# New instruction orders, a new split of the outer products and ScalarE's Tanh in the middle and the scans of a fused attention and state-space kernel

## The chip, the cores and the metric

The kernel runs on the 8 cores of one Trainium2 chip. Each core takes 2 of the 16 batches and works alone; the cores exchange nothing. The time is the device time of the slowest core in microseconds (us). A core has five engines with a queue each: TensorE (PE; PEld is its weight load), VectorE (DVE), ScalarE (ACT), GpSimd (POOL) and SyncE (SP). An engine works its queue in order; engines wait for each other on semaphores.

## The reference

Two layers, each added to its input, for x of 16 x 128 x 128. The first is a graph attention in four rounds:

```python
for t in range(4):
    xc = x_ctx * mask
    x_joint = concat([x_loc, xc, lin(x_loc, w_pl) * lin(xc, w_pc)])
    q, k, v = lin(x_joint, w_q), lin(x_joint, w_k) * f(cmd), lin(x_joint, w_v) * f(cmd)
    edge = leaky(sum_i where(adj == i, q @ w1[i] + k @ w2[i], 0))
    prob = softmax(where(adj > 0, edge, -9e15))
    x_ctx = lin(concat([xc, prob @ v]), w_mu)
x = x + lin(concat([x_loc, x_ctx]), w_cb)
```

The second is a state-space layer with 256 channels and 16 states, whose recurrence is clipped:

```python
xr, gate = split(x @ W_in.T)
xc = silu(causal_conv4(xr + t_emb) + b_conv)
xn = layernorm(xc) * ln_g + ln_b
Bm, Cm, dt = split(xn @ W_xproj.T)
Ad = 1 + 0.01 * tanh(dt @ W_dt.T + b_dt) * (-tanh(A_log))
Bd = Bm * minimum(norm(xn), 1)
h = clip(h * Ad + Bd * xn, -10, 10)      # over 128 steps
y = sum_n Ct * h + D * xn
x = x + (y * silu(gate)) @ W_out.T
```

## The kernel before

`build_program` writes out by hand what each engine does, one function per engine, with a semaphore for each step; the order of calls there is the order in the queue. There is no scheduler. `b` is one of the core's two batches, `u` a unit.

**Front (to about 53 us).** Attention, eight slots (four rounds by two batches).

**Middle.** For each batch: convolution into a PSUM bank (`condition`, `convolve`), SiLU (XS), moments (`spread`, `moments`, `variance`), normalized input XN, projections PRJ, step size `th` by Tanh on ScalarE, decay `adec`, its reciprocal `ia`, transposed by TensorE (`turn_decay`) and multiplied up by a short scan (`inv`, 48 x 128). `inv` turned back (`turn_products`) gives BT (input weights), `at` (growth) and CT (output weights). `inv` is also split into three bf16 parts (p1, the remainder `rest`, p2, Y3), with which the clip's bounds are made. TRI is the triangle matrix scaled by the capped norm (`cap_root` on GpSimd). `first_factors` and `first_states` make the first column of the states. `gate` and its SiLU make GATE. SiLU of batch 0's convolution is made with Tanh (`silu_product`); that of batch 1 and both gates use ScalarE's Silu.

**Scans.** 256 channels by 16 states are 32 groups of 128 rows; four groups are a unit, so 8 units per batch, 16 in all (`UPB`, `UNITS`). One unit goes: an outer product E of XN and BT (512 wide, `outer`), made on VectorE, GpSimd or ScalarE (`e_engine`; on ScalarE by sixteen parts, one per state); TensorE's `upper(u)`: four matmuls TRI,E (eight passes) and one with Y3, into a bank; ScalarE copies it to HI (the upper bound); TensorE's `lower(u)` turns the bank into the lower bound; VectorE's `scan(u)` of the bank and HI to V, on the path of all; GpSimd's `weighted(u)` multiplies V by the output weights CR (VectorE for the last); TensorE's `collect(u)` sums over states into y. `side` tables hang the small steps of batch 1's preparation, the skip part (XD), the linear part (MT, XQ) and the output weights (`rows_of_bc`, `weights_everywhere`) between the units. Banks rotate by four, V by `NV` = 4. At the end `gate` makes Z, `project_out` projects, `result` adds the input and SyncE stores. `stay_warm` runs matmuls on zeros (`idle`), `WARM` says how many at each of six places.

The queue on TensorE in the scans before, which sets where `collect` stands:

```python
for u in range(UNITS):
    upper(u)
    if u >= 1:
        lower(u - 1)
    if u in side:
        side[u]()
    if u >= 4:
        collect(u - 4)
```

Of the kernel before, what the change touches and what calls it, by code (L numbers as in the profile page):

```python
# [21 lines left out]
P = 128  # L22
# [6 lines left out]
OC = 2  # L29
# [18 lines left out]
XS_GAIN = (2, 1)  # L48
MAGIC = 1597463007.0
ROOT_STEPS = 3  # L50
NV = 4
WARM = (8, 3, 2, 2, 2, 8)
ACT_UNITS = 11
# [32 lines left out]
def build_program(nc, xT, adj, w128, mask, rows, ind, bits, small, w16, out):  # L86
    with ExitStack() as ctx:
# [90 lines left out]
        TH = sb("TH", [P, DI])  # L178
# [7 lines left out]
        rest = sb("rest", [IROWS, B, S])  # L186
# [8 lines left out]
        at = sb("at", [P, B, NST])  # L195
# [16 lines left out]
        def row(name, a=0, b=None):  # L212
# [15 lines left out]
            conv_product conv_tanh gate_product xs_ready gate_ready stats_ready moments_ready centred  # L228
# [23 lines left out]
        def e_engine(u):  # L252

            if u >= ACT_UNITS:
                return "act"
            return "dve" if u in (1, 2, 8, 9, 10) else "pool"
# [3 lines left out]
        def wait_e(eng, u):  # L260
            k = e_engine(u)
            if k == "act":
                eng.wait_ge(s["e_act_ready"], NST)
            elif k == "pool":
                eng.wait_ge(s["e_pool_ready"], E_ORDER[k].index(u) + 2)
            else:
                eng.wait_ge(s["e_dve_ready"], E_ORDER[k].index(u) + 1)
# [30 lines left out]
        def _(pe):  # L298
# [223 lines left out]
            def upper(u):  # L522

                k = u % NBANKS
                if u >= NBANKS:
                    pe.wait_ge(s["v_ready"], u - NBANKS + 1)
                elif u < B:
                    pe.wait_ge(s["gate_ready"], u + 1)
# [4 lines left out]
                for g in range(GU):  # L533
                    if u == 0 and g == 0:
                        pe.wait_ge(s["e_pool_ready"], 1)
                    elif u == 0 and g == GU // 2:
                        wait_e(pe, u)
                    mm(bank[k][:, g * S:(g + 1) * S], E[:, u, g * P:(g + 1) * P], TRI[:, u // UPB, :], g == 0, False)
# [14 lines left out]
            def collect(u):  # L553
# [34 lines left out]
            def first_factors(b):  # L588

                pe.wait_ge(s["first_rows_ready"], 2 * (b + 1))  # L590
                pe.wait_ge(s["tri_ready"], b + 1)
                mm(bank[6 + b][:, 192:193], FIRST[:, b, 0, :], TRI[0:1, b, 0:1])
                mm(bank[6 + b][:, 193:195], FIRST[:, b, 1, :], SIGNS).then_inc(s["first_product"], 1)
# [21 lines left out]
            def project_out(b, c):  # L615
# [3 lines left out]
                if c == OC - 1:  # L619
# [38 lines left out]
            for u in range(UNITS):
# [5 lines left out]
                if u >= 4:  # L664
                    collect(u - 4)
            lower(UNITS - 1)
            for c in range(OC):
                project_out(0, c)
            for u in range(UNITS - 4, UNITS):
                collect(u)  # L670
            for c in range(OC):
                project_out(B - 1, c)

        @block.vector
        def _(v):
# [224 lines left out]
            def running_sums(b):  # L900

# [468 lines left out]
```

## Time and profile before

| what | value |
|---|---|
| median of 3 runs (lowest to highest) | 114.94 us (114.67 to 115.65) |
| the profiled execution | 114.21 us |
| its span, slowest core (core 2) | 112.4 us |
| spans of the eight cores | 109.7 to 112.4 us |
| busy: TensorE, VectorE, GpSimd, ScalarE | 98.0, 71.9, 36.4, 36.3 us |
| instructions | 1975 |

Times in the text are microseconds from the start of that span. The span leaves out 1.81 us of the execution. Busy times say little here, since no engine is busy all through the scans; what an instruction waited for is read from the timeline, which names the releaser of the idle time in front of it in brackets. Neighbouring instructions of one form are merged in a row; its duration runs from the first one's start to the last one's end.

### The profile page before, as it was taken

The numbers are of one execution on the slowest core, as the hardware profiler recorded it, in microseconds if no ns is written. First come the engines' busy times: TensorE is split into PE (matmuls) and PEld (weight loads), VectorE is DVE, ScalarE is ACT, GpSimd is POOL, SyncE is SP. The second block draws the span as 40 slices with busy tenths as digits, with TensorE's granted clock in tenths as the row PEclk, the third lists the DMA queues.
The fourth block names the chain that finished last, engine by engine and source line by source line (L and its number), as shares of the span: only waits on it lengthen the run. The fifth ranks groups of instructions, "written<-read, shape, count | busy, mean of one in ns | idle before, by whom it ended". The sixth has DMA issues, their size and how long they took to land.

```text
span 112.4 us, 1975 instructions; the slowest of 8 cores (109.7 to 112.4 us)
## 1 busy us (share of the span) xinstructions
PE 98.0 (87%) x733; PEld 72.5 (65%) x733; DVE 71.9 (64%) x190; ACT 36.3 (32%) x104; POOL 36.4 (32%) x54
## 2 busy tenths in 40 slices
PE   6996999799999999999989979934959994999961
PEld 2543897678878879786867648823736672675631
DVE  5402431768769778765637788989097996176781
ACT  5030001233433332422674035600252984123200
POOL 2000101000192000000204924299942786247640
PEclk9999999999999999999999999998599999999998
DMA  3799950000000000000000000000000000000001
GB/s 42 147 258 290 296 208 13 0 6 3 0 0 0 6 3 0 0 0 6 0 0 0 0 0 0 6 3 0 0 0 0 0 9 0 0 0 0 0 6 47
DMA packets 1948, 3.79 MB, mean 34 GB/s; under 512 B 241, under 2 KB 1154, under 8 KB 1938
## 3 DMA queue, kind: packets, MB, share of 16 engines
q1 hardware_dynamic: 1440, 3.21, 10.6%
q10 hardware_dynamic: 498, 0.44, 1.2%
q8 instruction: 6, 0.10, 0.3%
q14 instruction: 4, 0.03, 0.1%
HBM read 3.52 MB, written 0.13 MB: 33 GB/s over the span
## 4 chain that ended last, share of the span: by engine, by line
PE 67%; DVE 11%; DMA 8%; issue 6%; POOL 3%; ACT 2%; ACTq 0%; DVEq 0%; POOLq 0%
PE banks L300 65%; DMA ADJ<-adj 8%; DVE V L989 2%; POOL E L274 2%; DVE ES L760 1%; DVE TRI L680 1%; POOL HI L279 1%; DVE UCUT L680 1%; PE banks L399 1%; DVE HI L279 1%; ACT L1071 1%; PE banks L493 1%; DVE NM L680 1%; DVE E L274 1%; ACT JUNK L1071 0%
## 5 line engine op out<-in xcount | busy, mean ns | idle before, releaser
L989 DVE TENSOR_TENSOR_SCAN V<-banks,HI 128x512 f32<-128x512 f32 x16 | 19.2, 1212 | 7.2 <-PE banks L300 7.2
L279 POOL TENSOR_TENSOR HI<-V,CR 128x512 f32<-128x512 f32 x15 | 19.7, 1323 | 11.2 <-DVE V L989 11.1
L300 PE MATMUL banks<-TRI,E 128*128 128x128 f32 x128 | 19.2, 295 | 0.2 <-DVE E L274 0.2
L300 PEld LDWEIGHTS banks<-TRI,E 128*128 128x128 f32 x128 | 16.5, 200 | 3.1 <-issue 2.7
L1071 ACT ACTIVATE HI<-banks 128x508 f32<-128x508 f32 x16 | 9.5, 594 | 26.4 <-PE banks L300 26.3
L300 PE MATMUL banks<-idle 128*128 128x512 bf16 x25 | 10.0, 547 | 1.0 <-DVE idle L685 1.0
L300 PE MATMUL banks<-HI,W 128*32 128x128 f32 x128 | 6.7, 286 | 4.4 <-POOL HI L279 4.3
L300 PE MATMUL banks<-Y,BITS 128*128 128x512 bf16 x32 | 10.2, 395 | 0.1
L760 DVE TENSOR_REDUCE ES<-banks 128x128 f32<-128x512 f32 x8 | 5.5, 691 | 6.0 <-PE banks L300 6.0
L300 PE MATMUL banks<-XC,W 128*128 128x128 f32 x44 | 9.3, 294 | 0.0
L1237 POOL TENSOR_TENSOR root<-root_of,consts 128x1 f32<-128x1 f32 x2 | 1.1, 563 | 23.2 <-DVE root_of L680 23.2
L300 PEld LDWEIGHTS banks<-HI,W 128*32 128x32 f32 x128 | 2.6, 108 | 8.3 <-POOL HI L279 4.7
L300 PEld LDWEIGHTS banks<-XC,W 128*128 128x128 f32 x44 | 6.9, 198 | 0.1
L274 POOL TENSOR_TENSOR E<-XN,BT 128x512 f32<-128x512 f32 (+1 forms) x7 | 6.5, 942 | 1.6 <-DVE BT L677 1.6
L1071 ACT ACTIVATE PT<-banks 128x128 f32<-128x128 f32 x8 | 2.2, 278 | 12.1 <-PE banks L399 12.1
L300 PEld LDWEIGHTS banks<-idle 128*128 128x128 bf16 x25 | 3.0, 135 | 4.6 <-issue 2.9
L1071 ACT ACTIVATE E<-XN,BT 128x160 f32<-128x160 f32 x16 | 5.5, 416 | 0.0
L300 PE MATMUL banks<-XT,W 128*128 128x128 f32 (+1 forms) x22 | 5.1, 314 | 0.0
L683 DVE SCALAR_TENSOR_TENSOR PP<-banks,W,PL 128x128 f32<-128x128 f32 x8 | 2.8, 350 | 3.0 <-PE banks L300 2.9
L1071 ACT ACTIVATE VT<-banks,pvb,pv 128x128 f32<-128x128 f32 x8 | 3.6, 453 | 3.1 <-PE banks L300 3.1
L1071 ACT ACTIVATE EX<-EL,nmax 128x128 f32<-128x128 f32 x8 | 3.2, 402 | 3.5 <-DVE nmax L769 3.5
L1216 POOL TENSOR_SCALAR nA<-nA 128x16 f32<-128x16 f32 x1 | 0.3, 287 | 12.4 <-ACT nA L1071 12.4
(180 smaller groups left out, 190.5 us busy)
## 6 DMA issues: line engine op xcount, KB each, us to landing
ROWS<-rows SPq DMA_DIRECT2D x1, 912.0 KB, 11.4
W<-w SPq DMA_DIRECT2D x2, 384.0 KB, 7.1
W<-w SPq DMA_DIRECT2D x1, 512.0 KB, 11.3
W<-w SPq DMA_DIRECT2D x1, 320.0 KB, 10.1
W<-w SPq DMA_DIRECT2D x1, 288.0 KB, 9.8
XT<-xT ACTq DMA_DIRECT2D x1, 128.0 KB, 6.2
ADJ<-adj ACTq DMA_DIRECT2D x1, 128.0 KB, 8.5
W<-w SPq DMA_DIRECT2D x1, 128.0 KB, 9.1
```

What stands on the lines that cost most here:

```text
L274: return e.tensor_tensor(E[:, u, first * P:(first + groups) * P].rearrange("p (g n c) -> p g n c", n=NST, c=CG), x4, b4, ALU.mult)
L279: return e.tensor_tensor(HI[:, u, :].rearrange("p (g t) -> p g t", g=GU), V[:, u % NV, :].rearrange("p (g t) -> p g t", g=GU), CR[:, u // ...
L300: return nc.tensor.matmul(o, a, b, start=start, stop=stop, **k)
L399: nc.tensor.transpose(bank[U_BANK[n % B]][:, TP], PR[:, n, :], ident).then_inc(s["p_turned"], 1)
L493: x = nc.tensor.transpose(bank[4 + b][:, c * S:(c + 1) * S], XS[:, b, c * P:(c + 1) * P], ident)
L680: return nc.vector.tensor_scalar(o, a, s1, s2, op0) if op1 is None else nc.vector.tensor_scalar(o, a, s1, s2, op0, op1)
L683: return nc.vector.scalar_tensor_tensor(out=o, in0=a, scalar=sc, in1=b, op0=op0, op1=op1)
L760: nc.vector.tensor_reduce(ES[:, n, :], banks[:, 0:TYPES, cols(n % B)].rearrange("p k j -> p j k"), AX.X, ALU.max).then_inc(s["es_ready"], 1)
L989: nc.vector.tensor_tensor_scan(V[:, u % NV, :], bank[u % NBANKS], HI[:, u, :], 0.0, ALU.max, ALU.min).then_inc(s["v_ready"], 1)
L1071: return nc.scalar.activation(o, i, f, bias=bias, scale=scale, **k)
L1216: ts(nA[:, 1, :], nA[:, 0, :], -0.01, None, ALU.mult).then_inc(s["na_ready"], 1)
L1237: tt(root[:, 0, b:b + 1], root_of[:, 0, b:b + 1], consts[:, 3:4], ALU.pow).then_inc(s["norm_root"], 1)
```

## The change

Nothing in the arithmetic of the result changes but the form of SiLU. The parts:

- **Tanh for all SiLUs.** Both convolutions and both gates use Tanh on ScalarE; VectorE multiplies (`silu_product(1)`, `silu_gate`). The factor of a half is carried by `XS_GAIN` and by `gate`. The Silu warm-up is gone.
- **Outer products.** Units 0, 8, 9, 10 on VectorE (unit 0 in two halves), 5 to 7 and 12 to 15 on ScalarE in two runs (`ACT_RUNS`), 1 to 4 and 11 on GpSimd. Before: 1, 2, 8, 9, 10 on VectorE, 11 to 15 on ScalarE, 0 and 3 to 7 on GpSimd.
- **Remainder and GpSimd's begin.** `rest` and `at` lie in PSUM; p1, p2 and TRI are made on ScalarE. GpSimd's first outer product waits for `rest_ready`.
- **First factors and states.** `first_factors` no longer reads TRI: the cap is in the FIRST row; `first_states` reads its factors from PSUM. On VectorE it stands between the remainder and Y3.
- **Orders.** Batch 1's convolution is turned and projected inside units 0 and 1; the side steps of batch 1 are moved; collects are done in groups; `project_out(0)` stands in unit 13; `condition(1)` is behind the turn and the kept context. `stay_warm` before unit 0 has 2 matmuls for 8. V has 6 buffers for 4, and units use the banks shifted by two.

```diff
-WARM = (8, 3, 2, 2, 2, 8)
-ACT_UNITS = 11
+WARM = (8, 3, 2, 2, 2, 2)
+ACT_RUNS = ((5, 8), (12, 16))
...
-            return "dve" if u in (1, 2, 8, 9, 10) else "pool"
+            return "dve" if u in (0, 8, 9, 10) else "pool"
...
-                    pe.wait_ge(s["e_pool_ready"], 1)
+                    pe.wait_ge(s["e_dve_ready"], 1)
...
-                mm(bank[6 + b][:, 192:193], FIRST[:, b, 0, :], TRI[0:1, b, 0:1])
-                mm(bank[6 + b][:, 193:195], FIRST[:, b, 1, :], SIGNS).then_inc(s["first_product"], 1)
+                mm(bank[6 + b][:, 192:194], FIRST[:, b, 0, :], SIGNS)
+                mm(bank[6 + b][:, 194:196], FIRST[:, b, 1, :], SIGNS).then_inc(s["first_product"], 1)
...
+            side = {0: lambda: turn_convolved(1), 1: lambda: (project(1), rows_of_bc(0)), 2: lambda: (weights_everywhere(0), linear_part(0), first_inputs(1)),
+                    3: lambda: (turn_decay(1), first_inputs_everywhere(1)), 4: lambda: turn_products(1), 5: lambda: (skip_part(0), add_linear(0)),
+                    6: lambda: first_factors(1), 7: lambda: (rows_of_bc(1), collects(0, 3)),
+                    8: lambda: (weights_everywhere(1), linear_part(1), collect(3)), 9: lambda: (skip_part(1), add_linear(1)),
+                    11: lambda: collects(4, 8), 13: lambda: [project_out(0, c) for c in range(OC)], 15: lambda: collects(8, 12)}
...
+            def silu_gate(b):
+
+                v.wait_ge(s["gate_tanh"], b + 1)
+                stt(GATE[:, b, :], GATE[:, b, :], 1.0, bank[b][:, 0:OC * S], ALU.add, ALU.mult).then_inc(s["gate_ready"], 1)
...
-                stt(rest[:, b, :], p1[:, b, :], NM12, inv[:, b, :], ALU.mult, ALU.add).then_inc(s["rest_ready"], 1)
+                stt(rest(b), p1[:, b, :], NM12, inv[:, b, :], ALU.mult, ALU.add).then_inc(s["rest_ready"], 1)
...
+            def running_sums(b):
+
+                act.wait_ge(s["cap_root"], b + 1)
+                act.wait_ge(s["w6_loaded"], 16)
+                a_(TRI[:, b, :], w("tri"), ACT.Copy, scale=root[:, 1, b:b + 1]).then_inc(s["tri_ready"], 1)
...
+            pool.wait_ge(s["rest_ready"], 1)
+            outer_pool(1)
+            outer_pool(2)
+            norm_root(1)
+            outer_pool(3)
+            outer_pool(4)
...
+            weigh(0)
+            cap_root(1)
+            weigh(1)
+            weigh(2)
+            weigh(3)
+            outer_pool(11)
+            weigh(4)
```

How it moves instructions. VectorE, from BT of batch 0 to the first states (BT input weights, E outer product, `banks` PSUM, HI the first columns there); before:

```order
L677 TENSOR_TENSOR BT<-PRJ,banks 128x16
L680 TENSOR_SCALAR TRI<-W,root 128x128
L934 CAST p2<-rest 48x128
L950 RECIPROCAL at<-banks 128x16
L683 SCALAR_TENSOR_TENSOR Y3<-p2,W,rest 48x128
L677 TENSOR_TENSOR CT<-PRJ,at 128x16
L680 TENSOR_SCALAR UNEG<-banks 128x32
L680 TENSOR_SCALAR UCUT<-UNEG,banks 128x32
L677 TENSOR_TENSOR HI<-UCUT,UNEG 128x32
```

The same stretch of VectorE now:

```order
L683 TENSOR_TENSOR BT<-PRJ,banks 128x16
L280 TENSOR_TENSOR E<-XN,BT 128x256 x2
L948 RECIPROCAL banks<-banks 128x16
L689 SCALAR_TENSOR_TENSOR banks<-p1,W,inv 48x128
L686 TENSOR_SCALAR UNEG<-banks 128x32
L689 SCALAR_TENSOR_TENSOR UCUT<-UNEG,banks 128x32
L689 SCALAR_TENSOR_TENSOR HI<-banks,UCUT 128x32
L689 SCALAR_TENSOR_TENSOR Y3<-p2,W,banks 48x128
L683 TENSOR_TENSOR CT<-PRJ,banks 128x16
```

Unit 0's outer product came in, TRI and p2 went to ScalarE, the remainder lies behind the outer product, and the first states moved ahead of Y3.

GpSimd from its first outer product on (E outer product, HI<-V,CR is `weighted`, root the two roots, XQ and XD reorder and skip); before:

```order
L274 TENSOR_TENSOR E<-XN,BT 128x256 x2
L1226 COPY XQ<-XN 128x4x4x8 x2
L1232 TENSOR_TENSOR XD<-XQ,ROWS 128x256
L274 TENSOR_TENSOR E<-XN,BT 128x512
L1237 TENSOR_TENSOR root<-root_of,consts 128x1
L274 TENSOR_TENSOR E<-XN,BT 128x512
L1242 TENSOR_SCALAR root_of<-ssq 128x1
L1244 TENSOR_TENSOR root<-root_of,consts 128x1
L274 TENSOR_TENSOR E<-XN,BT 128x512 x3
L279 TENSOR_TENSOR HI<-V,CR 128x512 x3
```

GpSimd now:

```order
L280 TENSOR_TENSOR E<-XN,BT 128x512 x2
L1276 TENSOR_TENSOR root<-root_of,consts 128x1
L280 TENSOR_TENSOR E<-XN,BT 128x512 x2
L1265 COPY XQ<-XN 128x4x4x8 x2
L1271 TENSOR_TENSOR XD<-XQ,ROWS 128x256
L285 TENSOR_TENSOR HI<-V,CR 128x512
L1281 TENSOR_SCALAR root_of<-ssq 128x1
L1283 TENSOR_TENSOR root<-root_of,consts 128x1
L285 TENSOR_TENSOR HI<-V,CR 128x512 x3
L280 TENSOR_TENSOR E<-XN,BT 128x512
```

The first `weighted` moved ahead of the cap root and of the last outer product, and three outer products left.

TensorE in the middle of the scans (TRI,E and Y3 are `upper` and `lower`, HI,W a collect, IDENT,BT and IDENT,CT `rows_of_bc(1)`, BCR the output weights, XD and MT the skip and linear part); before, from unit 7 on:

```order
L300 MATMUL banks<-TRI,E 128x128 x4
L300 MATMUL banks<-Y3,BITS 128x512 x2
L598 MATMUL banks<-IDENT,BT 16x128
L599 MATMUL banks<-IDENT,CT 16x128
L300 MATMUL banks<-HI,W 32x128 x4
L300 MATMUL banks<-TRI,E 128x128 x4
L300 MATMUL banks<-Y3,BITS 128x512 x2
L300 MATMUL banks<-BCR,SMALL 128x128
L300 MATMUL banks<-BCR 128x128
L300 MATMUL banks<-HI,W 32x128 x4
```

The same units on TensorE now:

```order
L306 MATMUL banks<-TRI,E 128x128 x4
L306 MATMUL banks<-Y3,BITS 128x512 x2
L609 MATMUL banks<-IDENT,BT 16x128
L610 MATMUL banks<-IDENT,CT 16x128
L306 MATMUL banks<-HI,W 32x128 x12
L306 MATMUL banks<-TRI,E 128x128 x4
L306 MATMUL banks<-Y3,BITS 128x512 x2
L306 MATMUL banks<-BCR,SMALL 128x128
L306 MATMUL banks<-BCR 128x128
L306 MATMUL banks<-HI,W 32x128 x4
L306 MATMUL banks<-TRI,E 128x128 x4
L306 MATMUL banks<-Y3,BITS 128x512 x2
```

The first collects stand here, three together; before, four had been done between units 4 and 7, one per unit.

## Rows read from the trace of the kernel before

**Rows 1.** VectorE's timeline, scans: start us, us, engine, line, operation, out<-in, count.

```profile
67.64 1.22 DVE L989 TENSOR_TENSOR_SCAN V<-banks,HI 128x512 f32<-128x512 f32 x1 [0.54 <-PE banks L300]
...
81.68 1.22 DVE L989 TENSOR_TENSOR_SCAN V<-banks,HI 128x512 f32<-128x512 f32 x1
...
105.58 2.34 DVE L989 TENSOR_TENSOR_SCAN V<-banks,HI 128x512 f32<-128x512 f32 x2 [0.65 <-PE banks L300]
```

**Rows 2.** Two stretches: us, busy of PE, PEld, DVE, ACT, POOL, granted clock, DMA.

```profile
74.00:76.00 2.00, 0.04 (x1) 0.00 (x0) 1.96 (x4) 0.00 (x0) 2.00 (x3) 1.00 0.01 4
78.00:80.00 2.00, 2.00 (x9) 1.84 (x10) 0.75 (x1) 0.00 (x0) 2.00 (x3) 0.50 0.00 0
```

**Rows 3.** TensorE's timeline, two waits in the scans.

```profile
77.45 0.50 PE L300 MATMUL banks<-HI,W 128*32 128x128 f32 x8 [3.41 <-POOL HI L279]
...
95.03 0.68 PE L300 MATMUL banks<-IDENT,XD 128*128 128x128 f32 x4 [1.54 <-issue]
```

**Rows 4.** GpSimd's timeline in the same stretch.

```profile
73.06 3.12 POOL L274 TENSOR_TENSOR E<-XN,BT 128x512 f32<-128x512 f32 x3
76.14 3.77 POOL L279 TENSOR_TENSOR HI<-V,CR 128x512 f32<-128x512 f32 x3
```

**Rows 5.** TensorE's timeline: idle matmuls, units 0, 1, 3, 4, 5, two collects.

```profile
61.10 1.90 PE L300 MATMUL banks<-idle 128*128 128x512 bf16 x8
...
63.46 1.16 PE L300 MATMUL banks<-TRI,E 128*128 128x128 f32 x8
64.46 0.38 PE L300 MATMUL banks<-Y,BITS 128*128 128x512 bf16 x1
...
66.04 1.13 PE L300 MATMUL banks<-TRI,E 128*128 128x128 f32 x8 [0.20 <-DVE E L274]
...
69.59 1.05 PE L300 MATMUL banks<-TRI,E 128*128 128x128 f32 x8
...
70.91 1.05 PE L300 MATMUL banks<-TRI,E 128*128 128x128 f32 x8
...
77.88 2.08 PE L300 MATMUL banks<-TRI,E 128*128 128x128 f32 x8
...
106.78 0.65 PE L300 MATMUL banks<-HI,W 128*32 128x128 f32 x16
```

**Rows 6.** ScalarE's timeline in the middle.

```profile
55.49 1.28 ACT L1071 ACT_TABLE_LOAD   x1
...
58.28 0.21 ACT L1071 ACTIVATE th<-PRJ 128x16 f32<-128x16 f32 x1
```

**Rows 7.** VectorE's timeline in the middle.

```profile
53.96 0.42 DVE L683 SCALAR_TENSOR_TENSOR XS<-TH,banks 128x256 f32<-128x256 f32 x1 [1.23 <-ACT TH L1071]
...
56.27 0.27 DVE L683 SCALAR_TENSOR_TENSOR PRJ<-banks,root,PB 128x48 f32<-128x48 f32 x1 [0.18 <-issue]
...
58.95 0.45 DVE L890 RECIPROCAL ia<-adec 128x48 f32<-128x48 f32 x1
...
61.20 0.17 DVE L677 TENSOR_TENSOR BT<-PRJ,banks 128x16 f32<-128x16 f32 x1
...
63.86 1.20 DVE L680 TENSOR_SCALAR UCUT<-UNEG,banks 128x32 f32<-128x32 f32 x1
```

**Rows 8.** Groups by form: outer products on two engines; count, busy us, mean ns.

```profile
L1071 ACT ACTIVATE E<-XN,BT 128x160 f32<-128x160 f32 x16 | 5.5, 416 | 0.0
...
L274 DVE TENSOR_TENSOR E<-XN,BT 128x512 f32<-128x512 f32 x5 | 3.6, 725 | 0.0
```

**Rows 9.** VectorE's timeline: the remainder of either batch.

```profile
60.82 0.34 DVE L683 SCALAR_TENSOR_TENSOR rest<-p,W,inv 48x128 f32<-48x128 bf16 x1
...
76.29 1.25 DVE L683 SCALAR_TENSOR_TENSOR rest<-p,W,inv 48x128 f32<-48x128 bf16 x1
```

**Rows 10.** VectorE's timeline at the end.

```profile
107.95 0.81 DVE L279 TENSOR_TENSOR HI<-V,CR 128x512 f32<-128x512 f32 x1
...
110.18 0.29 DVE L677 TENSOR_TENSOR OUT<-banks,X 128x128 f32<-128x128 f32 x1 [0.38 <-PE banks L300]
```

More of the change, by code:

```diff
@@ L564, in collect, with collects @@
                     x.then_inc(s["y_product"], 1)
+            def collects(a, b):
+                for u in range(a, b):
+                    collect(u)
             def skip_part(b):
@@ L663, in _ @@
                     side[u]()
-                if u >= 4:
-                    collect(u - 4)
             lower(UNITS - 1)
[L667 to L672, printed above, removed]
+            collects(12, UNITS - 1)
+            project_out(B - 1, 0)
+            collect(UNITS - 1)
+            project_out(B - 1, 1)
         @block.vector
@@ L1003, in _ @@
             normed(0)
+            silu_gate(0)
             step_times_a(0)
@@ new lines, in _ @@
+            keep_turned(SLOTS - 1)
+            turned(0)
+            gate_tanh(0)
+            step_size(0)
+            squares(0)
+            conv_tanh(1)
+            first_decays(0)
+            running_sums(0)
+            first_part(0)
+            first_inputs(0)
+            gate_tanh(1)
+            second_part(0)
+            outer_states(0, 0, 2)
+            upper(0)
+            turned(1)
+            outer_states(0, 2, 2)
+            upper(1)
+            keep_rows(0)
+            outer_states(0, 4, 2)
@@ new lines, in _ @@
+            step_size(1)
+            upper(2)
+            keep_weights(0)
+            squares(1)
+            first_decays(1)
+            outer_states(0, 6, 3)
+            upper(3)
+            outer_states(0, 9, 3)
+            first_part(1)
+            upper(4)
+            outer_states(0, 12, 4)
+            second_part(1)
+            running_sums(1)
+            first_inputs(1)
+            upper(5)
+            outer_states(1, 0, 2)
+            upper(6)
+            outer_states(1, 2, 2)
@@ L1201, in _ @@
+            upper(7)
+            keep_rows(1)
+            outer_states(1, 4, 2)
+            upper(8)
+            keep_weights(1)
+            outer_states(1, 6, 3)
+            upper(9)
+            outer_states(1, 9, 3)
+            upper(10)
+            outer_states(1, 12, 4)
+            for u in range(11, UNITS):
+                upper(u)
         @block.gpsimd
```

231 lines of the change are left out of this document (100 added, 131 removed).

## The prediction

> **What bounds the kernel now.** I read the scans on VectorE first, because every one of the sixteen units ends in one. They take 1.12 us each back to back (2.34 us for two), yet the first begins at 67.64 and the last ends at 107.92: 40.3 us for 18 us of scanning [rows 1]. So no engine's throughput sets the end; the entry into the units does, and the waits between them. Next the hole: unit 4's scan starts only at 81.68 [rows 1], and in 74 to 76 us TensorE does almost nothing while VectorE and GpSimd are full [rows 2]. TensorE's own timeline names what it waited for: `collect(0)`, queued behind `upper(4)`, had to wait 3.41 us for GpSimd's first `weighted` [rows 3], and GpSimd had been making the outer products of units 5 to 7 until 76.1 [rows 4]. The same stall costs a second time: from 78 to 80 us the granted clock is 0.50, the 1.2 GHz level [rows 2], and a group of eight passes takes 2.08 us instead of 1.05 [rows 3, 5]. Last, a stall of 1.54 us at 95.03, before the skip product of batch 1 [rows 3].
>
> **Entry: from 56 us to the first scan.** In the run before, `th(0)` could follow PRJ (56.27) but runs at 58.28, since a table load of 1.28 us, GATE and XS(1) stand ahead of it on ScalarE [rows 6, 7]. With Tanh alone no second load is left, and `th(0)` stands behind PRJ: 56.6. VectorE takes over one `silu_gate` ahead of `tha`, at the 0.42 us of its XS row [rows 7]; then `tha` 57.3, `ia` 57.7 to 58.1 instead of 58.95 to 59.40: 1.3 us gained, 0.4 of the load's saving spent. TensorE now turns `ia` at once, and `turn_products` is no longer behind `project(1)`; with XSEL, the small scan and the moved `silu_product(1)` (0.42) BT falls at 60.0 instead of 61.20 [rows 7]: 1.2 us.
>
> Behind BT, VectorE makes unit 0's outer product in two halves, some 0.75 us together by its own 512-wide row [rows 8], done at 60.85. Two idle matmuls instead of eight save 6 x 0.24 = 1.4 us of TensorE (1.90 us for eight [rows 5]), so the first factors are out at 61.0 and `upper(0)` begins there, not at 63.46 [rows 5]. Its last matmul waits for Y3: growth and remainder on VectorE to 61.35, p2 on ScalarE to 61.7, three first-state steps of 0.3, Y3 to 62.4. So the bounds product starts at 62.45 instead of 64.46 [rows 5]. One of the three steps is UCUT, which took 1.20 us before [rows 7]. Its second tensor lies in PSUM now, so I price it like the undisturbed remainder, 0.34 [rows 9]; if GpSimd's outer product, begun just before it, still holds it, 0.9 us are added.
>
> Unit 1 now comes from GpSimd: begun at 61.35, done at 62.4 (1.04 us each in a run of three [rows 4]). TensorE turns XS(1) (0.25), does `upper(1)` from 62.95 (before: 66.04, when VectorE had made that product [rows 5]) and `lower(0)` at 64.15; the first scan starts at 64.6. That is **3.0 us sooner**.
>
> **Units 0 to 7.** Between scans 0 and 1 VectorE prepares batch 1: PRJ, XN, `tha`, `adec`, `ia`, 1.3 us of work. Now GpSimd is in its outer products 3 and 4, reorder and skip at that time. What a VectorE step with two SBUF tensors costs then is shown by `rest`: 0.34 us with GpSimd idle, 1.25 us when issued right behind a GpSimd start, ending when that operation ended [rows 9]. I charge 0.8 us for XN, `tha` and `adec` together; scan 1 starts at 67.8. XSEL and the small scan then precede scan 2 (69.6), BT(1), its reciprocal and CT follow, and `left_over(1)`, again with two SBUF inputs, meets the third `weighted`: 0.9 us charged. Scan 3 starts at 73.0. VectorE's outer product of unit 8 meets the next one (0.9): scan 4 at 76.05, **5.6 us sooner** than 81.68 [rows 1]. That is the hole: GpSimd no longer makes three outer products ahead of its first `weighted`, and the collects no longer stand between units. TensorE has two gaps of 0.7 and 1.3 us here (XSEL(1) behind scan 1; the last part of ScalarE's units 5 to 7), far under the 3.41.
>
> ScalarE's 32 parts, 96 and 128 wide, cost at most the 0.42 us of the 160-wide row, at least the 0.21 of `th` [rows 6, 8]; I take 0.27, since they overlap. At 0.42 the sixteen parts of units 5 to 7 end 1.3 us later, when TensorE comes for them; that enters the upper end.
>
> **Units 7 to 15.** VectorE: scan 4, outer product 9, scan 5 to 79.0, then first states of batch 1, 0.85 us. `rows_of_bc(1)` waits for these until 79.85 (a gap of 1.5 us), three collects follow at 0.33 each (0.65 for two [rows 5]), then `upper(8)` and `lower(7)` at 1.32 for a unit [rows 5]: scan 7 at 82.8. A unit with two small products and a collect: scan 8 at 85.0. Its skip product needs `causal(1)`, which VectorE does only behind scan 8: the 1.54 us stall of before stays [rows 3], one unit earlier. Skip and linear part 1.1, a unit 1.32: scan 9 at 89.0, scan 10 at 90.35; four collects, scans 11 and 12 at 92.8 and 94.3. Here a new wait: `project_out(0, 1)` in unit 13 waits for the gate that VectorE does behind scan 12, until 95.8, and `upper(14)` is queued behind it: 1.4 us lost. Scans 13 and 14 at 97.6 and 98.95, four collects, scan 15 at 100.2 to 101.35.
>
> **Tail.** Before, VectorE's last `weighted` at 107.95 is followed by the end of OUT at 110.47, 2.52 us [rows 10]. Now `result(0)` stands ahead of the gate, and one half of the projection ahead of the last collect: 0.5 us more. 101.35 + 3.0 = 104.4, which is 6.1 us sooner.
>
> One race is open: outer product 9 and GpSimd's `weighted(4)` are both released by the end of scan 4. If GpSimd wins, 1.26 us are added [rows 4]; I charge half, 0.6. **Sum: -5.5 us**, a span of 106.9 instead of 112.4, 108.7 in the profiled execution's own terms (114.21). That execution is 0.73 us under the median of the three runs, so against 114.94 the forecast is **109.4 us**.
>
> Bounds. Lower: none of the charged holds happens (0.8 + 0.9 + 0.9 + 0.6): 106.2. Upper of the same course: each of the eight steps concerned (CEN, XN, `tha`, `adec`, `left_over`, three outer products) held for a whole GpSimd operation, 8 x 1.2 = 9.6 instead of the 3.2 charged, of which the TensorE gaps named absorb about half: +3.2, 112.6; a held UCUT falls into the first of them.
>
> What `rest` shows is put into a rule by the Trainium skill ("SBUF — State Buffer", Who interferes with whom): an instruction of VectorE with two SBUF inputs contends with a GpSimd instruction that reads SBUF, the pair of ports is an exclusive lock, and whoever issues second waits to the end of the other. It speaks against this change, which puts four GpSimd outer products in a row beside batch 1's preparation; taken for all eight steps it is the first rival below, while charging them at their undisturbed rows would give the lower bound of 106.2. The case's row bears the rule out for `scalar_tensor_tensor`; for XN, CEN and the small `tha` no row here shows an overlap.
>
> **Rivals.**
> *The hold takes most of it* (0.10): as in the upper bound, and two of the held steps in front of TensorE's gaps instead of inside: 112.6 to 113.6. For it: GpSimd is nearly without a pause from 61.4 to 73. Against: it needs every issue to fall just behind a GpSimd start.
> *No net change* (0.07): the end is set by batch 1's first states, not by the entry. Before, they stand behind scan 4 (81.68 [rows 1]). If the steps from XN(1) to `start_ready(1)`, which I put at 65.9 to 79.85, slip by 5 us, TensorE stands at `rows_of_bc(1)` and the time is about 114.5. For it: TensorE has one queue and `rows_of_bc(1)` is in the middle of it. Against: that chain has only four scans between its steps.
> *Slower* (0.05): TensorE's clock. Six idle matmuls are gone just where TensorE waits for `ia`, `inv`, the factors and Y3; if the clock falls to 1.2 GHz there and stays, each unit's eight passes take 1.0 us more [rows 3, 5] and the two wide products 0.4. It decides from the fourth unit on (4 x 1.4 = 5.6 against 5.5 gained); at eight units, with 3 us absorbed in gaps, 109.4 + 11.2 - 3 = 117.6. Against: in this trace the level fell only after the 3.4 us wait, not after the 1.54 us one, and none of my gaps passes 1.6.
> *More is gained* (0.08): no hold and no race, and the gate of batch 0 done in time: 105.5.
> That the change does not do what it says would show as two table loads or GpSimd before the remainder; the built order rules both out.
>
> **Chances.** Forecast 0.70 for 106.2 to 112.6. The range 106.0 to 113.3 leaves out no change, slower and part of the other two. About 1% (1.1 us) is what a measurement of this kernel can tell from no change. Faster by over 1%: forecast, more gained and the first rival, 0.87; within 1%: 0.08; slower: 0.05.
>
> **What would show it.** Right: one table load; `ia(0)` near 58; first scan near 64.6, unit 4 near 76, unit 8 near 85, the last ending near 101.4; no 3 us wait of TensorE for GpSimd; gaps before `rows_of_bc(1)`, the skip product of batch 1 and the second half of `project_out(0)`; clock at 1.00 throughout the units. Wrong: a VectorE step of over 1 us in a row with GpSimd in most of the places named, or a granted clock of 0.5 between 58 and 75 us.

## The result and the profile after

| kernel | median (lowest to highest), us | runs |
|---|---|---|
| before | 114.81 (113.96 to 115.65) | 4 |
| changed | 108.64 (108.46 to 109.03) | 4 |

The ratio is 0.947, with a 95% interval of 0.939 to 0.954: 6.2 us less. The forecast was 109.4 in a range of 106.0 to 113.3. The profiled execution took 109.03 us; its slowest core, core 1, spans 107.2 us, the others 102.8 to 106.3.

The cores do not start the middle at the same time. So stages are counted here from one instruction, the start of VectorE's SiLU product XS of batch 0 (53.96 in [rows 7]); from there to the last scan the cores of the changed kernel agree within 0.1 us, but for one difference told below. First VectorE's timeline on core 1, with the columns of [rows 1].

```profile
54.68 0.42 DVE L689 SCALAR_TENSOR_TENSOR XS<-TH,banks 128x256 f32<-128x256 f32 x1 [1.23 <-ACT TH L1063]
...
58.57 0.45 DVE L901 RECIPROCAL ia<-adec 128x48 f32<-128x48 f32 x1
...
66.73 1.22 DVE L986 TENSOR_TENSOR_SCAN V<-banks,HI 128x512 f32<-128x512 f32 x1 [1.86 <-PE banks L306]
...
73.44 0.92 DVE L689 SCALAR_TENSOR_TENSOR banks<-p,W,inv 48x128 f32<-48x128 bf16 x1
...
75.84 0.68 DVE L280 TENSOR_TENSOR E<-XN,BT 128x512 f32<-128x512 f32 x1
76.44 1.21 DVE L986 TENSOR_TENSOR_SCAN V<-banks,HI 128x512 f32<-128x512 f32 x1
77.58 0.66 DVE L280 TENSOR_TENSOR E<-XN,BT 128x512 f32<-128x512 f32 x1
...
81.39 1.03 DVE L280 TENSOR_TENSOR E<-XN,BT 128x512 f32<-128x512 f32 x1
...
98.04 3.88 DVE L986 TENSOR_TENSOR_SCAN V<-banks,HI 128x512 f32<-128x512 f32 x3 [1.91 <-PE banks L306]
...
101.95 0.69 DVE L285 TENSOR_TENSOR HI<-V,CR 128x512 f32<-128x512 f32 x1
...
104.88 0.29 DVE L683 TENSOR_TENSOR OUT<-banks,X 128x128 f32<-128x128 f32 x1 [0.58 <-PE banks L306]
```

Unit 4's scan stood at 81.68 in [rows 1], 27.7 us behind XS; now it is at 76.44, 21.8 behind. The hole of [rows 2] is gone. The same view of core 3:

```profile
51.30 0.42 DVE L689 SCALAR_TENSOR_TENSOR XS<-TH,banks 128x256 f32<-128x256 f32 x1 [1.24 <-ACT TH L1063]
...
62.06 1.22 DVE L986 TENSOR_TENSOR_SCAN V<-banks,HI 128x512 f32<-128x512 f32 x1 [0.56 <-PE banks L306]
...
100.52 0.29 DVE L683 TENSOR_TENSOR OUT<-banks,X 128x128 f32<-128x128 f32 x1 [0.89 <-PE banks L306]
```

The first scan comes 10.8 us behind XS on core 3 and 12.05 on core 1, and the 1.3 us stay to the end of the scans. TensorE's timeline says why. Core 1, beside [rows 3, 5]:

```profile
60.78 0.60 PE L306 MATMUL banks<-idle 128*128 128x512 bf16 x2
...
62.13 1.79 PE L306 MATMUL banks<-TRI,E 128*128 128x128 f32 x8
...
64.57 1.69 PE L306 MATMUL banks<-TRI,E 128*128 128x128 f32 x8
...
74.38 1.13 PE L306 MATMUL banks<-TRI,E 128*128 128x128 f32 x8 [1.45 <-ACT E L1063]
...
87.06 0.68 PE L306 MATMUL banks<-IDENT,XD 128*128 128x128 f32 x4 [1.54 <-issue]
...
96.19 0.49 PE L306 MATMUL banks<-Z,W 128*128 128x128 f32 x2 [1.28 <-DVE Z L689]
```

Core 3, the same two groups of units 0 and 1:

```profile
58.76 1.16 PE L306 MATMUL banks<-TRI,E 128*128 128x128 f32 x8
...
60.53 1.06 PE L306 MATMUL banks<-TRI,E 128*128 128x128 f32 x8
```

Two stretches of core 1, columns as in [rows 2] (the granted clock is the third figure from the end):

```profile
62.00:64.00 2.00, 2.00 (x11) 1.87 (x12) 1.81 (x10) 0.80 (x3) 1.73 (x2) 0.62 0.00 0
64.00:66.00 2.00, 2.00 (x11) 1.86 (x10) 0.87 (x3) 1.39 (x4) 2.00 (x4) 0.53 0.00 0
```

On cores 0, 1, 2 and 4 the clock was at the 1.2 GHz level in the first two units, with TensorE busy all the time; on the other four the same passes went at 2.4. Both kinds of core had run the same instructions, at the same distances from XS to within 0.02 us. On cores 0, 3 and 5 the clock fell once more ahead of the end (granted 0.50 in 100 to 102 us on core 3), and OUT comes 0.3 to 0.5 us later behind the last scan there than on the others.

One core of the kernel before had shown such a fall, with eight idle matmuls. On its core 6 they took 3.43 us, for the 1.90 of core 2 in [rows 5], and the first scan came 14.43 us behind XS, for 13.7 on the other seven:

```profile
60.08 3.43 PE L300 MATMUL banks<-idle 128*128 128x512 bf16 x8
```

GpSimd on core 1, beside [rows 4]:

```profile
62.27 2.09 POOL L280 TENSOR_TENSOR E<-XN,BT 128x512 f32<-128x512 f32 x2 [2.85 <-DVE banks L689]
...
72.93 1.27 POOL L285 TENSOR_TENSOR HI<-V,CR 128x512 f32<-128x512 f32 x1 [0.17 <-DVE V L986]
75.82 1.83 POOL L285 TENSOR_TENSOR HI<-V,CR 128x512 f32<-128x512 f32 x1 [1.62 <-DVE V L986]
77.61 1.55 POOL L280 TENSOR_TENSOR E<-XN,BT 128x512 f32<-128x512 f32 x1
```

Two of its instructions last longer than their like, 1.83 us against 1.27 and 1.55 against 1.04, by 0.56 and 0.51. VectorE's outer products of units 8 and 9, which began at the same moments, took 0.68 and 0.66: GpSimd waited there, not VectorE.

### The profile page after: what moved, and what is told of

Same layout as the page of the kernel before. It is cut to its first block, busy times and chain, and to the rows that moved or that the text cites. A ratio compares the mean times of both kernels' runs of the same rounds, so it can differ in the third digit from the quotient of the medians.

```text
span 107.2 us, 1987 instructions; the slowest of 8 cores (102.8 to 107.2 us)
## 1 busy us (share of the span) xinstructions
PE 92.7 (86%) x727; PEld 72.3 (67%) x727; DVE 66.5 (62%) x187; ACT 40.3 (38%) x124; POOL 35.8 (33%) x52
## 3 DMA queue, kind: packets, MB, share of 16 engines
q1 hardware_dynamic: 1440, 3.21, 10.8%
## 4 chain that ended last, share of the span: by engine, by line
PE 69%; DVE 10%; DMA 8%; issue 5%; ACT 3%; POOL 2%; ACTq 0%; DVEq 0%; POOLq 0%
PE banks L306 67%; DMA ADJ<-adj 8%; DVE V L986 2%; DVE ES L766 1%; POOL HI L285 1%; ACT E L1063 1%; DVE Z L689 1%; PE banks L405 1%; ACT L1063 1%; DVE NM L686 1%; ACT HI L1063 1%; POOL root L1276 1%; DVE OUT L683 1%; DVE ia L901 0%; DVE XN L689 0%
## 5 line engine op out<-in xcount | busy, mean ns | idle before, releaser
L306 PEld LDWEIGHTS banks<-TRI,E 128*128 128x128 f32 x128 | 17.0, 205 | 2.6 <-issue 2.1
L1063 ACT ACTIVATE E<-XN,BT 128x96 f32<-128x96 f32 (+1 forms) x32 | 10.1, 376 | 0.0
L306 PE MATMUL banks<-idle 128*128 128x512 bf16 x19 | 7.8, 545 | 1.0 <-DVE idle L691 1.0
L280 POOL TENSOR_TENSOR E<-XN,BT 128x512 f32<-128x512 f32 x5 | 5.7, 1164 | 2.9 <-DVE banks L689 2.9
L306 PE MATMUL banks<-HI,W 128*32 128x128 f32 x128 | 4.9, 278 | 0.8 <-POOL HI L285 0.8
L306 PEld LDWEIGHTS banks<-HI,W 128*32 128x32 f32 x128 | 3.1, 109 | 2.6 <-POOL HI L285 1.3
L306 PEld LDWEIGHTS banks<-idle 128*128 128x128 bf16 x19 | 2.2, 137 | 3.5 <-issue 2.3
```

The costliest lines, as they stand in the source:

```text
L280: return e.tensor_tensor(E[:, u, first * P:(first + groups) * P].rearrange("p (g n c) -> p g n c", n=NST, c=CG), x4, b4, ALU.mult)
L306: return nc.tensor.matmul(o, a, b, start=start, stop=stop, **k)
L1063: return nc.scalar.activation(o, i, f, bias=bias, scale=scale, **k)
```

## The experiments

Each kernel was timed beside the kernel before on the same chip; its median there was 115.32, 114.92, 115.13 and 114.80 us in the four sittings. Intervals are of the ratio to it, at 95%.

**1. The table load.** The changed kernel with Silu for batch 0's gate:

```diff
-a_(GATE[:, b, :], bank[b][...], ACT.Tanh, scale=0.5)
+a_(GATE[:, b, :], bank[b][...], ACT.Silu if b == 0 else ACT.Tanh, ...)
-silu_gate(0)
```

> The changed kernel with one ScalarE table load of 1.28 us put back: batch 0's gate uses Silu again (and VectorE's silu_gate(0), 0.41 us, is not needed). Theory (the load stands in front of th, and th in front of the entry): th(0) 1.3 us later, the decay's reciprocal about 0.6 to 0.9 us later because VectorE is 0.4 us sooner free, first scan 0.6 to 0.9 us later, and the end as much later: 109.2 to 109.5 us against 108.6 of the changed kernel. Rival (TensorE's queue sets the entry, the Tanh form is worth nothing): th later, first scan and end within 0.2 us of the changed kernel's.

109.39 us, 0.950 (0.946 to 0.953). ScalarE on core 3, whose PRJ ended at 56.94:

```profile
55.89 1.28 ACT L1063 ACT_TABLE_LOAD   x1
...
57.47 0.21 ACT L1063 ACTIVATE th<-PRJ 128x16 f32<-128x16 f32 x1
```

`ia` began 4.04 us behind XS instead of 3.90. The load lies in part beside VectorE's moments and the projection: `th` began 0.50 us later (3.38 behind XS for 2.88), not 1.3. VectorE in turn had no `silu_gate(0)` (0.41 us) ahead of `tha`. So the exchange of the load for VectorE's multiply is worth 0.14 us to the path, and the expected 0.6 to 0.9 did not come; what the load alone would cost was not measured. What had held `th` before must be something else: experiment 11.

**2. Only GpSimd's order.** The kernel before, with its first `weighted` between the outer products 5 to 7:

```diff
-cap_root(1)
-for u in ahead[2:]: outer(nc.gpsimd, u)
 ... weighted(nc.gpsimd, u)
+if u == 1: cap_root(1)
+if u < 3: outer(nc.gpsimd, ahead[2 + u])
```

> The kernel before with one thing changed: GpSimd does weighted(0), (1), (2) in between its outer products of units 5, 6, 7 and ahead of the wait for batch 1's cap root, instead of behind all three. Theory (the hole is GpSimd's queue order): the 3.4 us wait of TensorE before collect(0) goes below 1 us, the clock stays at 1.00 there, the scan of unit 4 starts 3 to 4 us sooner (27.7 us behind batch 0's SiLU product before), and the end is 2.5 to 4 us sooner: 111 to 112.3 us against 114.8. Rival (batch 1's preparation on VectorE and TensorE takes the place of that wait): unit 4's scan at most 1.5 us sooner, end at most 1.2 us sooner: 113.6 or more.

115.29 us, 0.998 (0.995 to 1.002): no gain. Unit 4's scan came 2.7 us sooner (25.0 behind XS for 27.7), but TensorE then stood elsewhere, and behind that wait its clock fell, here on core 0:

```profile
83.09 0.55 PE L300 MATMUL banks<-TRI,FIRST 1*128 1x1 f32 x2 [3.79 <-DVE TRI L680]
...
84.58 2.08 PE L300 MATMUL banks<-TRI,E 128*128 128x128 f32 x8
```

VectorE on the same core, in batch 1's preparation:

```profile
72.81 1.23 DVE L677 TENSOR_TENSOR tha<-th,nA 128x16 f32<-128x16 f32 x1
...
77.26 1.08 DVE L926 CAST p<-inv 48x128 bf16<-48x128 f32 x1
...
78.75 1.17 DVE L934 CAST p<-rest 48x128 bf16<-48x128 f32 x1
...
81.59 1.35 DVE L680 TENSOR_SCALAR TRI<-W,root 128x128 f32<-128x128 f32 x1
```

Steps of some 0.2 to 0.3 us ended only with GpSimd's instruction beside them. So the hole was not one order's fault: with it mended, these steps and the first factors, which read TRI then, made a wait of the same size. On three cores OUT still came 1.0 us sooner; on the other five the clock stayed low longer behind the wait (granted 0.50 all through 84 to 88 us on core 0, only through 82 to 84 on core 1), and the slowest core counts.

**3. Idle matmuls.** The changed kernel with `WARM[5]` = 8 for 2.

> The changed kernel with eight idle matmuls instead of two in front of unit 0. In the changed kernel's trace four of eight cores run unit 0 and 1 at a granted clock of about 0.5, and there every scan is 1.3 us later than on the other four. Theory (the missing idle matmuls let the clock fall): granted clock 1.00 on all cores between 58 and 66 us; unit 0 starts 1.3 to 1.5 us later than on an undisturbed core, the first scan 0.8 to 1.0 us later (11.6 behind the SiLU product), so the end of the slowest core within 0.5 us of the changed kernel's, either way. Rival (the clock falls for another reason): still some cores at half the clock there, first scan at 12.9 to 13.1 on them, the time 0.8 to 1.4 us longer.

108.95 us, 0.945 (0.940 to 0.950). The clock stood at 1.00 in the first units on all eight cores, and the first scan came 11.8 us behind XS everywhere:

```profile
60.57 1.90 PE L306 MATMUL banks<-idle 128*128 128x512 bf16 x8
...
62.93 1.16 PE L306 MATMUL banks<-TRI,E 128*128 128x128 f32 x8
```

Against 10.8 and 12.05 with two: the clock is bought with 1.0 us on every core, and the time is the same.

**4. GpSimd's begin.** The changed kernel without GpSimd's wait for the remainder:

```diff
-pool.wait_ge(s["rest_ready"], 1)
 outer_pool(1)
```

> The changed kernel without GpSimd's wait for the remainder: it begins the outer product of unit 1 as soon as BT is there, beside VectorE's own two halves of unit 0. Theory (a VectorE step with two SBUF tensors and a GpSimd operation exclude each other, so the wait protects the entry): VectorE's two halves or the remainder are held by up to 1.05 us, Y3 0.3 to 1.0 us later, first scan between 0.3 sooner (unit 1's product is there earlier) and 0.7 us later; end within 0.5 us of the changed kernel's or up to 0.7 later. Rival (no exclusion that matters): the remainder at the same time, unit 1's product 1.2 us sooner, first scan unchanged or up to 0.3 us sooner, since upper(1) stands behind Y3.

111.19 us, 0.965 (0.961 to 0.968): some 2 us of the gain, by the ratios, are given up. VectorE on core 5, whose clock held; 0.76 and 0.26 us in the changed kernel:

```profile
59.47 1.63 DVE L280 TENSOR_TENSOR E<-XN,BT 128x256 f32<-128x256 f32 x2
...
61.19 0.99 DVE L689 SCALAR_TENSOR_TENSOR banks<-p,W,inv 48x128 f32<-48x128 bf16 x1
```

The two steps alone are 1.60 us longer, and Y3 is 1.46 us later. The clock fell on the other seven cores. The wait earns its place.

**5. Two small steps earlier.** The changed kernel with

```diff
 scan(7)
+causal(1)
 scan(8)
-causal(1)
...
-if u == UPB + 4: gate(0, 1)
+if u == UPB + 2: gate(0, 1)
```

> The changed kernel with two small VectorE steps earlier: the causal cut of batch 1 ahead of scan 8 and not behind it, and the second gate of batch 0 behind scan 10 and not behind scan 12. Theory, as the prediction had it: TensorE's stalls of 1.54 us ahead of the skip product of batch 1 and of 1.28 us ahead of the second half of project_out(0) are on the path that sets the end, so both go and the end comes about 2.5 us sooner: some 106.1 against the 108.6 of the changed kernel; counted from the SiLU product of batch 0, scan 9 begins at about 32.1 (33.6 now) and scan 13 at about 39.3 (42.1 now) on cores whose clock holds. Rival: another engine is next to late (GpSimd's weighted, which frees V, or the collects), and half of it is given back: about 107.3, with a new wait of about 1 us in units 9 to 13.

105.54 us, 0.918 (0.911 to 0.924). Both waits are gone from TensorE's timeline:

```profile
84.59 0.61 PE L306 MATMUL banks<-IDENT,XD 128*128 128x128 f32 x4
...
91.98 0.61 PE L306 MATMUL banks<-Z,W 128*128 128x128 f32 x4
```

Scan 9 begins 31.8 us behind XS (33.6), scan 13 at 38.7 (42.1): a little more than the theory, with nothing given back.

**6. Collects one per unit again**, in the changed kernel:

```diff
+if 5 <= u < 9: collect(u - 5)
+if u >= 8: collect(u - 4)
-collects(0, 3) ... collect(3) ... collects(4, 8) ... collects(8, 12)
```

> The changed kernel with its collects one behind each unit again (unit 0's behind unit 5, and so on) and not in groups of three, one and four. Theory: the groups matter in two ways, a collect on its own takes 0.36 to 0.5 us against some 0.27 in a group, twelve times 0.15 = 1.8 us, and one that stands behind a unit waits for GpSimd's weighted of some units before; about 1.5 us slower, 110.1. Rival: GpSimd's weighted is early enough by its new order, so that TensorE waits for none, and the extra passes fall into the gaps ahead of rows_of_bc(1), the skip product and project_out: within 0.5 us of the changed kernel's 108.6.

110.52 us, 0.962 (0.956 to 0.968): some 1.8 us slower than the changed kernel, by the ratios. VectorE's scans 10 and 11 on the slowest core:

```profile
91.92 1.22 DVE L990 TENSOR_TENSOR_SCAN V<-banks,HI 128x512 f32<-128x512 f32 x1 [0.65 <-PE banks L306]
93.80 1.22 DVE L990 TENSOR_TENSOR_SCAN V<-banks,HI 128x512 f32<-128x512 f32 x1 [0.65 <-PE banks L306]
```

A unit with a collect of its own takes 1.88 us. In the changed kernel a unit without one takes 1.32 and one with four takes 2.52: 0.56 us each alone, 0.30 in a group. TensorE waited over 1 us for GpSimd only for the last but one (1.29 us), so the loss is of the passes, as the theory had it. Its total was met with a difference per collect of 0.26 us instead of the 0.15 assumed, part of which falls into gaps: by the trace the last scan ends 2.3 us later on cores whose clock held.

**7. Casts on VectorE again.** The changed kernel with p1, p2 and TRI of batch 1 on VectorE:

```diff
 products(1)
+first_part(1)
...
 left_over(1)
+second_part(1)
...
 all_parts(1)
+running_sums(1)
```

> The changed kernel with the two casts p1 and p2 and the triangle matrix of batch 1 on VectorE again, as in the kernel before, beside GpSimd's outer products and weighted; the remainder stays in PSUM. Theory: what VectorE reads from and writes to SBUF there stands until GpSimd's instruction ends, so the three steps, some 0.2 to 0.3 us each undisturbed, take about 1 us each as in the run with only GpSimd's order changed (1.08, 1.17, 1.35 us); scans 2 to 7 slip by 1 to 3 us and the time is 109.6 to 111.5. Rival: VectorE has that much slack beside its scans in batch 1's preparation, and the time stays within 0.5 us of 108.6 though the steps are held.

109.22 us, 0.954 (0.945 to 0.963); its interval overlaps that of the changed kernel. By the trace the last scan comes 0.7 us later on the six cores whose clock held in the first units, and 1.7 us later on the other two, each against its like. VectorE on core 1, of the six:

```profile
69.25 0.22 DVE L932 CAST p<-inv 48x128 bf16<-48x128 f32 x1
...
70.98 1.18 DVE L689 SCALAR_TENSOR_TENSOR banks<-p,W,inv 48x128 f32<-48x128 bf16 x1
72.19 0.28 DVE L936 CAST p<-banks 48x128 bf16<-48x128 f32 x1
...
73.97 0.28 DVE L686 TENSOR_SCALAR TRI<-W,root 128x128 f32<-128x128 f32 x1
```

On the six neither was right: none of the three was held, and they cost their own 0.78 us, without slack to hide in. On the two (cores 0 and 6) the theory was right for the first cast. Core 0:

```profile
70.25 1.14 DVE L932 CAST p<-inv 48x128 bf16<-48x128 f32 x1
```

It ended, at 71.39, with GpSimd's `weighted`, which had run from 70.04 to 71.31. On core 1 the cast began 0.03 us ahead of that `weighted` (69.25 and 69.28), on core 0 it began 0.21 us behind. A hold is a matter of the moment, not of the kind of step alone.

**8. The tail.** Kernel 5 and a new order at the end:

```diff
-collects(12, UNITS - 1); project_out(B - 1, 0); collect(UNITS - 1)
+collects(12, UNITS); project_out(B - 1, 0)
 project_out(B - 1, 1)
...
+if u == UPB + 5: result(0)
...
-result(0)
 gate(B - 1, 0)
```

> The two earlier small steps and a new order at the end: result(0) ahead of scan 13, the gate of batch 1's first half directly behind the last weighted, and the last collect ahead of both halves of project_out(1). Theory: the two stalls give 2.5 us and the end, 3.2 us from the start of the last weighted to the end of OUT now, comes back to the 2.5 of the kernel before: 0.7 us more, about 105.4. Rival: the last gates wait for the collects anyway, so the new order gives nothing beyond the earlier steps: equal to that kernel within 0.2 us.

103.94 us, 0.903 (0.896 to 0.911); the interval just meets that of kernel 5. VectorE's last `weighted` and OUT:

```profile
98.34 0.69 DVE L285 TENSOR_TENSOR HI<-V,CR 128x512 f32<-128x512 f32 x1
...
100.45 0.29 DVE L682 TENSOR_TENSOR OUT<-banks,X 128x128 f32<-128x128 f32 x1 [0.58 <-PE banks L306]
```

2.40 us from the one's start to the other's end, 3.22 in the changed kernel and 2.52 before [rows 10]: the 0.8 us are there.

**9. Four idle matmuls** in kernel 8 (`WARM[5]` = 4).

> The kernel with two earlier small steps and the new order at the end, with four idle matmuls ahead of unit 0 and not two. Theory: the granted clock falls at the first units on half the cores with two idle matmuls and on none with eight, and eight cost 1.0 us of TensorE ahead of the first factors; four cost some 0.3 us (the first factors wait 0.22 us for ScalarE anyway), and if they keep the clock, the first scan begins 11.0 us behind the SiLU product on all cores and not at 12.1 on half of them: about 103.0 against 103.94. Rival: four are too few, the clock still falls on half the cores, and the time is 104.0 to 104.3.

103.56 us, 0.902 (0.898 to 0.906): in the total not to be told from kernel 8. In the trace the clock held in the first units on all eight cores (eight passes of unit 0 in 1.16 us), and the first scan came at 10.9 on each:

```profile
60.77 1.04 PE L306 MATMUL banks<-idle 128*128 128x512 bf16 x4
```

Over the eight kernels with two idle matmuls the groups of units 0 and 1 were slow on 30 of 64 cores; with four or eight in this order (experiments 3, 9 and 12), on none of 24.

**10. Unit 5 on GpSimd** in kernel 8:

```diff
-ACT_RUNS = ((5, 8), (12, 16))
+ACT_RUNS = ((6, 8), (12, 16))
 outer_pool(4)
+outer_pool(5)
```

> The kernel with two earlier small steps and the new order at the end; besides, GpSimd makes unit 5's outer product, right behind that of unit 4, and ScalarE makes units 6 and 7 alone. Theory: TensorE waits 1.45 us at unit 5 for ScalarE's last part and has no gap of that size behind it until the tail, so this wait is on the path; GpSimd has a pause of 1.6 us ahead of its fourth weighted that takes the 1.04 us: about 102.7 against 103.94. Rival: the longer run on GpSimd holds VectorE's small SBUF steps of batch 1 (tha and the remainder, up to 1 us each), scans 1 to 3 come later, and the time is 104 to 105.

104.85 us, 0.911 (0.902 to 0.920): no gain. The wait of 1.45 us is gone on every core. On the four whose clock held, VectorE's `tha` of batch 1 was held in its place, and TensorE waited for the first states; core 0:

```profile
66.39 1.03 DVE L682 TENSOR_TENSOR tha<-th,nA 128x16 f32<-128x16 f32 x1
```

```profile
78.09 0.27 PE L609 MATMUL banks<-IDENT,BT 128*16 128x128 f32 x1 [0.97 <-DVE HI L688]
```

On the other four `tha` took 0.26 us, and still scan 8 came only 0.06 us sooner than in kernel 8: there the wait was not on the path by itself, since VectorE's steps from scan 3 to scan 6 stand without a pause.

**11. The order of the entry alone**, in the kernel before; table load, outer products and eight idle matmuls stay:

```diff
+step_size(0); squares(0)
 convolved(1)
-step_size(0); squares(0)
...
+turn_decay(0); first_inputs(0); first_inputs_everywhere(0)
 turn_convolved(1)
+turn_products(0)
 gate(1)
-first_inputs(0); turn_decay(0); first_inputs_everywhere(0)
 project(1)
-turn_products(0)
```

> The kernel before, with two orders of its middle changed and nothing else: on ScalarE the step size and the squares of batch 0 ahead of the Silu of batch 1's convolution, on TensorE batch 0's decay and its products turned ahead of batch 1's convolution turned, its gate and its projection. Table load, idle matmuls, outer products and all engines stay. Theory: in the entry the order behind batch 1's convolution costs the 1.1 us and not the table load, so the inverse decay begins about 4.1 us behind the SiLU product of batch 0 (4.99 before), BT at about 6.2 (7.25) and the first scan near 12.7 (13.7); the end comes about 1 us sooner at most, 113.9 against 114.9, as the hole at unit 4 stays. Rival: unit 4's wait for GpSimd and batch 1's later projection take it back: no difference within 0.5 us.

114.90 us, 0.997 (0.993 to 1.001). `ia` came 3.86 us behind XS, BT 6.33 and, on five cores, the first scan at 12.8, as the theory said; OUT came 0.6 to 0.9 us sooner on these. On the other three the eight idle matmuls themselves went at the lower clock, and the first scan came at 14.5. TensorE on core 1, one of them:

```profile
58.33 3.57 PE L300 MATMUL banks<-idle 128*128 128x512 bf16 x8
...
75.45 0.65 PE L300 MATMUL banks<-HI,W 128*32 128x128 f32 x8 [3.40 <-POOL HI L279]
```

Since the slowest core counts, nothing is left of it, and the hole at unit 4 stays. So 1.1 us of `ia` can be had by the order alone: before, the Silu of batch 1's convolution stood ahead of `th` on ScalarE and waited for TensorE.

**12. All together.** Kernel 9, unit 5's outer product on GpSimd behind `skip(0)`, and on VectorE

```diff
-scan(5); first_states(1); scan(6); outer_dve(10); scan(7)
+first_states(1); scan(5); scan(6); scan(7); outer_dve(10)
```

> The kernel with the earlier small steps, the new order at the end and four idle matmuls; besides, GpSimd makes unit 5's outer product, but behind the skip of batch 0 and not in front of the reorder, ScalarE units 6 and 7 alone, and VectorE makes batch 1's first states ahead of scan 5 and unit 10's outer product behind scan 7. Theory: with unit 5's outer product in front of the reorder, tha was held 1.03 us and TensorE waited 0.97 us for the first states, which hid the gain of the 1.45 us wait at unit 5; behind the skip it meets scan 1 and scan 2, which do not stand back for GpSimd, and with the first states 1.1 us sooner TensorE does not wait at rows_of_bc(1): scan 7 some 0.6 us and scan 8 some 0.9 us sooner, about 102.7 against 103.56. Rival: VectorE is the bound from scan 3 to scan 7 (its steps stand there without a pause), and another hold takes the place of the first: 103.4 to 104.

101.97 us (101.57 to 102.40, six runs), 0.887 (0.883 to 0.892): the fastest, and more than expected. VectorE on core 2: `tha` is not held, and scan 7 comes 25.8 us behind XS (53.68 here), for 27.2 in kernel 9:

```profile
66.42 0.26 DVE L682 TENSOR_TENSOR tha<-th,nA 128x16 f32<-128x16 f32 x1
...
79.47 1.22 DVE L985 TENSOR_TENSOR_SCAN V<-banks,HI 128x512 f32<-128x512 f32 x1 [0.66 <-PE banks L306]
```

## Why the prediction came out, and where it missed

In us behind XS of batch 0; "predicted" is the walk's time less 53.96, core 3 is one whose clock held up to the last scan, core 1 one whose clock fell in the first units.

| step | predicted | core 3 | core 1 |
|---|---|---|---|
| `ia(0)` begins | 3.74 | 3.90 | 3.89 |
| first scan | 10.64 | 10.76 | 12.05 |
| scan 1 | 13.84 | 13.36 | 14.52 |
| scan 4 | 22.09 | 20.50 | 21.76 |
| scan 8 | 31.04 | 29.58 | 30.87 |
| last scan ends | 47.39 | 45.95 | 47.24 |
| OUT ends (with the race's 0.6) | 50.44 (51.04) | 49.51 | 50.49 |

- **Entry: right in its times, not in the part of the table load.** 10.76 against 10.64 where the clock held, 2.9 us sooner than before. Of `ia`'s 1.1 us the Tanh form with its multiply is worth 0.14 (experiment 1), the order on ScalarE and TensorE practically all (11). Of the first scan's 2.9 us the order is worth 0.9 (11), the six idle matmuls 1.0 (3), for 1.4 us of TensorE in the walk; the other 0.9 (unit 0's product on VectorE, the new place of Y3, GpSimd's later begin) was not separated.
- **"Clock at 1.00 throughout the units": wrong.** This step failed, by a sign that the prediction itself had named, a granted clock of 0.5 between 58 and 75 us. The rival had the place right, the six missing idle matmuls, but not the size: the fall lasted two units, not eight, and cost 1.3 us on half the cores. "None of my gaps passes 1.6" was no argument, since here no wait of that kind stood in front of the fall. Nor was "the level fell only after the 3.4 us wait": that is so in the middle and the scans of core 2, but not on core 6 of the same trace, where it fell in the idle matmuls.
- **The charged holds (0.8 + 0.9 + 0.9 + 0.6): mostly wrong.** Of XN, `tha` and `adec` none was held by more than 0.1 us (`tha` 0.17 us on core 1, 0.26 on core 3); the remainder was, 0.92 for 0.26; the outer products of units 8 and 9 took 0.68 and 0.66, and GpSimd waited in their place; that of unit 10, uncharged, took 1.03. Some 1.0 us in all for 3.2 charged. The race was not run as written: behind scan 4 GpSimd had unit 11's outer product ahead of `weighted(4)`, which began only at 79.13. UCUT took 0.25 us: priced right (0.34).
- **These two misses cancel.** Up to scan 4 the walk was 1.6 us late, mostly by its holds, and half the cores 1.3 us late by the clock. That the median lies within 0.8 us of the forecast is owed partly to that.
- **The gap of 1.5 us before `rows_of_bc(1)`: wrong in size.** The first states ended at 80.17 and the product began at 80.31, so TensorE hardly waited: VectorE was earlier by the holds that did not come.
- **The later waits: right.** 1.54 and 1.28 us stood where named (1.54 and 1.4), and experiment 5 shows that they were on the path; 1.45 stood for ScalarE's parts (1.3), but experiment 10 shows that this one was not, as long as VectorE's order stayed. The tail is 3.2 us for 3.0.
- **The hole: right in its place.** The 3.41 us wait is gone. Why needs more than GpSimd's order: that order alone brought nothing (2). The four steps shown held there took 4.8 us together; in the changed kernel `tha` is not held, and the other three are off VectorE. How much of the rest is the two or three outer products taken from GpSimd and how much the first factors without TRI was not separated, nor were the six buffers of V and the shifted banks tried alone; batch 1's casts moved to ScalarE are worth 0.7 to 1.7 us (7).
- **Two sums.** By its own terms the rival "more is gained" comes to 104.8, not 105.5 (106.2 less the 1.4 of the gate), and the three chances of "faster" add up to 0.88, not 0.87. Neither moves the forecast.

What was read of the lock was borne out: in experiment 4 a step of 0.26 us took 0.99 once GpSimd began beside it. The Trainium skill ("SBUF — State Buffer", Who interferes with whom) says that issue order decides who blocks. The casts of experiment 7 agree, 1.14 us behind GpSimd's start and 0.22 ahead of it; so do the remainder, 0.92 us on VectorE, and unit 11's product, 1.55 us on GpSimd, begun 0.03 us behind VectorE's. What the prediction lacked was the moment of each issue, which a walk with errors of 0.5 us cannot give.

## What to carry to other kernels

Price a hold between two engines at both ends and on both engines, and put the likely value low where both begin within some hundredths of a us, since the other engine may be the one that waits. Before crediting the removal of a slow instruction, such as a table load, look whether the one behind it waits for something else in any case, and what its replacement costs another engine. Work that only keeps an engine busy is part of a queue's timing: take it out in steps, and look at every core, since the slowest counts.

## What the runs showed of the hardware that was not expected

The granted clock of cores that had run the same instructions at the same distances differed: 1.16 us for eight passes on four cores, 1.6 to 2.1 on the others. With four or eight idle matmuls ahead this happened on none of 24 cores of the changed order; with eight in the kernel before and in experiments 2 and 11 it happened on one, one and three of eight, and then within these (3.43, 3.36 and up to 3.57 us for 1.90). What decides it on one core and not on the next stays open.

VectorE's outer product of unit 8 began at 75.84 and GpSimd's `weighted` at 75.82 by the record; yet it was GpSimd's that was longer by 0.56 us. By the record this goes against the order of issue, and 0.02 us may be too little for the record to tell; the same pair came out alike on all eight cores.
